# Ten GpSimd scatters leave the end of each edge pass and are issued in the dense stage, behind its first gathers

## The chip, the cores and the metric

The kernel runs on one core of one Trainium2 chip. The metric is the device time of one execution in microseconds (us). Three executions of the kernel before took 5719.15, 5727.08 and 5727.69 us, so their median is 5727.08 us. A fourth execution was profiled.

The core's engines run side by side, each with its own instruction stream: PE (matrix multiply), DVE (vector), ACT (scalar), POOL (GpSimd) and SP (which here only starts DMAs). They meet through semaphores, and at the end of every stage all five meet at a barrier.

## The reference

Four graph layers run one after the other on 6250 nodes with 64 features and 206250 directed edges, sorted by destination. Each layer gathers a row per edge, reduces the edges of one destination, and ends with a residual and a layer norm:

```
src, dst = cat([s, d, loop]), cat([d, s, loop]); sort both by dst      # 206250 edges
x = layernorm(x + L0(x, edge_attr_32))   # relu([x[src], x[dst], e] @ W1 + b1) @ W2 + b2, summed by dst
x = layernorm(x + L1(x, edge_attr_16))   # GATv2, 4 heads: softmax over the edges of a dst, batch norm, gelu
x = layernorm(x + L2(x))                 # GAT, 1 head, elu
x = layernorm(x + L3(x))                 # mean of x[src] by dst
```

The change touches layers L0 (named `mlp` in the kernel) and L1 (named `gatv2`, printed as `gatv` in the trace). L2 and L3 use other functions.

## The kernel before

For each of the two layers the program runs `edge_pass` and then `dense` (the loop over `layers[:2]` in `build`).

**The edge pass.** The edges are cut into 1612 tiles of 128, and seven tiles make a batch (231 batches). POOL issues one indirect DMA per tile (L507), which gathers the source rows of 128 edges from DRAM. PE and DVE make the message of each edge, and for each edge the running sum of its destination inside its tile. SP stores these rows to a DRAM table `sums_<layer>` (L409). A destination whose edges cross tiles needs what the earlier tiles hold. These carries are computed from the last row of every tile: the tail rows of the first 200 batches are loaded near the end of the pass (`load_tails`, from batch 216 on), scanned, and turned back into rows (`carried_rows`, in SBUF). ACT writes them there (L812) and raises `back_copied`. POOL scatters them to the DRAM table `carry_<layer>` with ten indirect DMAs (L514, `RA` = 10), each of 128 rows, after its last gather of the pass. SP, at the end of the pass, waits for the last stores to land.

**The barrier.** The pass is one `nc.Block()`, and its end (the trace gives it line L207) is a drain of each engine and a barrier of all five.

**The dense stage.** It handles the 49 blocks of 128 nodes. POOL's stream is written out by hand: in the `mlp` layer it first waits for `ranked` (DVE works out, for each node, the row of its last tile); then it fetches the first blocks of `sums_<layer>` with indirect DMAs (L1713): one block in `mlp` (`EARLY` = 1), eight in `gatv2` (`EARLY_SOFT` = 8); then it waits for the carries of the last 31 batches, which DVE, PE and ACT compute at the start of this stage (`back_copied`, from ACT L1787); then it scatters those in three indirect DMAs (L1722); then it fetches the remaining 48 or 41 blocks. SP waits until all 13 scatters have landed (`scattered`) and loads the carry table in seven pieces (L1680). DVE waits, chunk by chunk (eight blocks; in `gatv2` groups of three, two, one and one chunks), for the fetched blocks and the loaded carries (`arrived`), and adds them (L1928 in `mlp`, L1867 and on in `gatv2`). All that follows in the stage hangs on these sums.

Of the kernel before, what the change touches and what calls it, by code (L numbers as in the profile page):

```python
# [29 lines left out]
HEADS = 4  # L30
# [9 lines left out]
NTP = RB * P  # L40
# [3 lines left out]
NP = KP * P  # L44
# [11 lines left out]
RA = TA // P  # L56
# [90 lines left out]
def wait(eng, sem, count):  # L147

    if not isinstance(count, int) or count > 0:
        eng.wait_ge(sem, count)  # L150
# [29 lines left out]
    return S["masks"][:, :, :, :].rearrange("p r a e -> p (r a e)")[0:M, NTP:2 * NTP]  # L180


def tail_turns(groups, arrays):

    first = groups[0][0]
    return [(to, (rows, c), (n - first) * B, k, j0, min(512 // k, B - j0)) for to, rows in arrays
            for c, (n, k) in enumerate(groups) for j0 in range(0, B, 512 // k)]
# [10 lines left out]
def edge_pass(nc, L, S, hist):  # L198

    soft = L.heads > 0  # L200
# [6 lines left out]
    with ctx:  # L207
# [6 lines left out]
        def sem(name):  # L214
            return ctx.enter_context(nc.semaphore(f"{L.name}_{name}"))
# [72 lines left out]
        work, masks = (S[k] for k in ("work", "masks"))  # L288
        work = work[:, :, :].rearrange("p k f -> p (k f)")
        masks = masks[:, :, :, :].rearrange("p r a e -> p (r a e)")  # L290
# [4 lines left out]
        fade, gate = masks[0:M, 0:TA], area[0:M, 0:TA]  # L295
        tails = masks[:, 0:2 * B * L.row].rearrange("p (c b w) -> p c b w", c=2, b=B)
        wide = masks[:, NTP:NTP + 2 * B * M].rearrange("p (c b w) -> p c b w", c=2, b=B)
        place = work if soft else masks[:, NTP:2 * NTP]
        carried_rows = place[:, 0:RA * L.row].rearrange("p (r w) -> p r w", r=RA)
        turns = tail_turns(PASS_TAILS, [(tail_sums, tails)] + ([(tail_max, wide)] if soft else []))  # L300
        rows_back = [(a, r) for a in ((state, top) if soft else (state,)) for r in range(RA)]
        backs = [rows_back[k:k + 512 // M] for k in range(0, len(rows_back), 512 // M)]
# [9 lines left out]
        written = sem("written")  # L312
# [23 lines left out]
        back, back_copied, chain_t = sem("back"), sem("back_copied"), sem("chain_t")  # L336
# [47 lines left out]
        def _(sp):  # L384
# [68 lines left out]
            def load_steps(n):  # L453

                for h, (k, m) in enumerate(PORTIONS):
                    if n == LOAD_AT[h]:
                        sp.wait_ge(step_stored, 16)
                        if h:
                            sp.wait_ge(tiles_hot, h)
                            sp.wait_ge(groups_made, k)  # L460
                        sp.dma_start(tile_of[:, 0:m, :].rearrange("p b e -> p (b e)"),
                                     S["step_of"][k * P:(k + m) * P].unsqueeze(0).to_broadcast([P, m * P])
                                     ).then_inc(tiles_in, 16)
                    g = (n - LOAD_AT[h]) * LOADS
                    w = min(LOADS, m - g)
                    if g >= 0 and w > 0:
                        _, firsts = nc.values_load_multi_w_load_instructions(
                            first_tile[0:1, k + g:k + g + w], engines=[sp.engine], min_val=0, max_val=NTP - P,
                            skip_runtime_bounds_check_because="the least of a tile's number and the last window's")
                        for j, first in enumerate(firsts):  # L470
                            sp.dma_start(step_rows[:, g + j, :], S["tile_rows"][bass.ds(first, P), :]
                                         ).then_inc(rows_in, 16)
# [27 lines left out]
        @block.gpsimd  # L500
        def _(pool):
            for n in range(NB):
                b = Batch(0, n)
                wait(pool, z_made, b.used(1 if soft or n < GQ else GQ - 2))
                for j in range(b.tiles()):
                    t = n * B + j
                    pool.indirect_dma_start(  # L507
                        out=G[:, b.gq, j * L.gathered:(j + 1) * L.gathered], out_offset=None, in_=L.gather_table,
                        in_offset=bass.IndirectOffsetOnAxis(ap=S["src_cols"][:, t:t + 1], axis=0)
                    ).then_inc(gathered[b.gq], 16)  # L510
            pool.wait_ge(written, 16 * (4 + 2 * HEADS * hist))
            for r in range(RA):
                pool.wait_ge(back_copied, max(g + 1 for g, some in enumerate(backs) if any(row == r for _, row in some)))
                pool.indirect_dma_start(  # L514
                    out=S["C_" + L.name], out_offset=bass.IndirectOffsetOnAxis(ap=S["carry_row"][:, r:r + 1], axis=0),
                    in_=carried_rows[:, r, :], in_offset=None, bounds_check=NP - 1, oob_is_err=False
                ).then_inc(S["scattered"], 16)

        @block.vector
        def _(dve):  # L520
# [132 lines left out]
            def carry_tails(n):  # L653
                v, through = nc.vector, S["through"]
                if soft and n == turns_at:
                    dve.wait_ge(tails_in, 16 * len(PASS_TAILS))
                    for c, (_, k) in enumerate(PASS_TAILS):
                        last = widen(v, L, wide[0:k, c, :, :], tails[0:k, c, :, :])
                    last.then_inc(wide_made, 1)
# [921 lines left out]
def dense(nc, L, S, nxt):  # L1581
# [5 lines left out]
    soft = L.heads > 0  # L1587
    H, M, K = L.heads, L.msg, KN
    T, C = S["T_" + L.name], S["C_" + L.name]
    ctx = ExitStack()  # L1590
    with ctx:
        def sb(name, shape, dt=F32):
            return ctx.enter_context(nc.sbuf_tensor(f"{L.name}_d_{name}", shape, dt))

        def sem(name):
            return ctx.enter_context(nc.semaphore(f"{L.name}_d_{name}"))

        node_sums = sb("node_sums", [P, K * L.row])
        sums = node_sums[:, :].rearrange("p (k w) -> p k w", k=K)
        into = sb("into", [P, K, L.row])  # L1600
        (n_rest, k_rest), TR = TAIL_GROUPS[-1], NT - TA
        tails = sb("tails", [P, 1, B, L.row])
        tail_sums = sb("tail_sums", [M, TR])
# [18 lines left out]
        back, back_copied, ranked = sem("back"), sem("back_copied"), sem("ranked")  # L1622
        carry_in = [sem(f"carry_in{c}") for c in range(NCH)]
        fetched = [S[f"fetched{c}"] for c in range(NCH)]
        scattered = S["scattered"]
# [35 lines left out]

        Tv = T.rearrange("(n p b) w -> n p (b w)", p=P, b=B)
        turns = tail_turns(TAIL_GROUPS[-1:], [(tail_sums, tails)] + ([(tail_max, wide)] if soft else []))
        backs = [(a, RB - RA) for a in ((state, top) if soft else (state,))]

        def span(c):

            k, m = CHUNKS[c]
            return slice(k, min(k + m, K))
# [36 lines left out]
        @block.gpsimd  # L1706
        def _(pool):
            if L.name == "mlp":
                pool.wait_ge(ranked, 1)

            def fetch(blocks):
                for k in blocks:
                    pool.indirect_dma_start(  # L1713
                        out=node_sums[:, k * L.row:(k + 1) * L.row], out_offset=None, in_=T,
                        in_offset=bass.IndirectOffsetOnAxis(ap=S["last_row"][:, k:k + 1], axis=0)
                    ).then_inc(fetched[k // CHUNK], 16)

            early = EARLY_SOFT if soft else EARLY
            fetch(range(early))
            pool.wait_ge(back_copied, len(backs))  # L1720
            for r in range(RA, RB):
                pool.indirect_dma_start(  # L1722
                    out=C, out_offset=bass.IndirectOffsetOnAxis(ap=S["carry_row"][:, r:r + 1], axis=0),
                    in_=rows[:, r - RA, :], in_offset=None, bounds_check=NP - 1, oob_is_err=False
                ).then_inc(scattered, 16)
            fetch(range(early, K))
            for c in range(NCH):
                pool.wait_ge(fetched[c], 16 * (span(c).stop - span(c).start) * done)

        @block.tensor  # L1730
        def _(pe):
# [3 lines left out]
            for n, (_, (src, c), _, k, j0, m) in enumerate(turns):  # L1735
                if soft and src is wide:
                    pe.wait_ge(wide_made, 1)
                wait(pe, copied, n - 1)
                for j in range(m):
                    last = pe.transpose(ps[n % 2][0:M, j * k:(j + 1) * k], src[0:k, c, j0 + j, 0:M],  # L1740
                                        S["ident"][0:k, 0:k])
                last.then_inc(turned, 1)
# [30 lines left out]
        def _(act):  # L1773
            for n, (dst, _, t0, k, j0, m) in enumerate(turns):
                act.wait_ge(turned, n + 1)
                act.activation(
                    dst[:, t0:t0 + k * B].rearrange("f (n b) -> f b n", b=B)[:, j0:j0 + m, :],
                    ps[n % 2][0:M, 0:m * k].rearrange("f (b n) -> f b n", b=m), ACT.Copy
                ).then_inc(copied, 1)
# [1062 lines left out]
def build(nc, A, out):  # L2842
# [10 lines left out]
    with ctx:  # L2853
# [41 lines left out]
        for n, L in enumerate(layers[:2]):  # L2895
            if n:
                clear_semaphores(nc, numbers)
            edge_pass(nc, L, S, hist=(n == 0))
            dense(nc, L, S, layers[n + 1])
# [41 lines left out]
```

## Time and profile before

| what | value |
|---|---|
| three executions | 5719.15, 5727.08, 5727.69 us |
| the profiled execution | 5718.07 us; its span, first to last instruction, 5716.4 us |
| POOL busy | 4010.8 us, 70% of the span |
| PE busy | 4382.4 us, 77% |
| DVE busy | 3825.8 us, 67% |
| end of the `mlp` pass | at about 2160.8 us; dense stage until about 2265.7 us |
| end of the `gatv2` pass | at about 4317.4 us; dense stage until about 4469.9 us |

A busy share is an average over stages with different limits. The two stage borders and the two dense stages are short (about 105 and 152 us), so they are read by the timeline and by what each engine waited for, not by the shares. In a timeline row the first two numbers are the start and the duration, and the bracket at the end says how long the engine stood idle before it and what ended that. The duration of a POOL indirect DMA is that of the engine's own work on it, not the transfer's.

### The profile page before, as it was taken

Reading aid. Unit: us, or ns where it says so; the run is one execution under the profiler, and the core shown is the slowest. Engines: PE = TensorE matmul, PEld = TensorE weight load, DVE = VectorE, ACT = ScalarE, POOL = GpSimd, SP = SyncE. Lnnn points to the kernel's source line nnn. Section 1 sums busy time; section 2 is a strip of 40 time slices with the busy share of each in tenths; the row PEclk is TensorE's granted clock in tenths of the full one; section 3 lists DMA queues with packets and bytes.
Section 4 is the critical chain, followed back from the end, with each engine's and each line's share of the span. In section 5 each row is a group of like instructions: output and inputs, shape, how many; then the busy total and the mean of one; then the engine's idle time right before and its main releaser. Section 6 shows DMA issues by size and latency. Waiting matters only on the chain. (4 is left out here: it accounts for less than half of the span.)

```text
span 5716.4 us, 104783 instructions
## 1 busy us (share of the span) xinstructions
PE 4382.4 (77%) x33518; PEld 3294.7 (58%) x33518; DVE 3825.8 (67%) x7688; ACT 1945.5 (34%) x4445; POOL 4010.8 (70%) x4125
## 2 busy tenths in 40 slices
PE   5687877777877776677788778778773799999499
PEld 4566766666766664566666667657652322222299
DVE  4222766666666424688778778778665699999755
ACT  1111333333333112222222222222121499999501
POOL 4766777777777775777777777777774377877444
PEclk8555877777677655666666665665555799999799
DMA  6845666666666543555555555555541443443397
GB/s 161 169 134 149 193 186 180 185 181 178 182 180 180 156 133 81 138 153 154 155 159 155 151 162 158 153 154 156 148 129 42 129 131 122 130 126 103 128 360 291
DMA packets 897044, 902.75 MB, mean 158 GB/s; under 512 B 635823, under 2 KB 779479, under 8 KB 880372
## 3 DMA queue, kind: packets, MB, share of 16 engines
q1 hardware_dynamic: 568404, 708.29, 39.2%
q0 software_dynamic: 115488, 115.45, 10.3%
q10 hardware_dynamic: 212608, 72.31, 5.5%
q8 instruction: 274, 4.49, 0.3%
q14 instruction: 270, 2.21, 0.1%
HBM read 656.88 MB, written 239.54 MB: 157 GB/s over the span
## 5 line engine op out<-in xcount | busy, mean ns | idle before, releaser
L507 POOL DMA_INDIRECT mlp_G<-mlp_src,src_cols x1612 | 1528.1, 948 | 566.4 <-issue 484.7
L507 POOL DMA_INDIRECT gatv_G<-gatv_src,src_cols x1612 | 1527.9, 948 | 532.7 <-issue 487.3
L871 PE MATMUL gatv_z<-attr_w,gatv_attrT 112*128 112x448 f32 x462 | 395.6, 957 | 453.3 <-DVE gatv_msg L597 437.0
L553 DVE TENSOR_TENSOR mlp_zs<-mlp_z,mlp_G 128x448 f32<-128x448 f32 x231 | 143.9, 623 | 861.4 <-DMA mlp_G<-mlp_src,src_cols 657.1
L871 PE MATMUL mlp_z<-attr_w,mlp_attrT 128*128 128x256 f32 (+1 forms) x924 | 423.9, 554 | 312.1 <-DVE mlp_hot L526 240.3
L2205 POOL TENSOR_TENSOR keys<-src_lo,gsoft_ring 128x512 f32<-128x512 f32 (+1 forms) x448 | 504.5, 1132 | 184.5 <-ACT src_lo L2348 174.6
L2270 PE MATMUL gsoft_acc<-keys,masks 128*64 128x512 f32 (+1 forms) x1568 | 555.8, 616 | 80.7 <-DVE keys L2444 43.8
L911 PEld LDWEIGHTS gatv_sums<-gatv_msg,gatv_same 128*128 128x128 f32 x3234 | 584.6, 277 | 0.1
L911 PE MATMUL gatv_sums<-gatv_msg,gatv_same 128*128 128x68 f32 x3234 | 583.2, 357 | 0.0
L911 PE MATMUL mlp_sums<-mlp_zs,mlp_same 128*128 128x64 f32 x3234 | 558.1, 343 | 2.2 <-ACT mlp_out_rows L756 2.2
L2434 DVE SCALAR_TENSOR_TENSOR src_lo<-gsoft_above,gsoft_steep,work 128x512 f32<-128x512 f32 (+1 forms) x784 | 541.2, 726 | 23.2 <-ACT src_lo L2348 18.0
L911 PEld LDWEIGHTS mlp_sums<-mlp_zs,mlp_same 128*128 128x128 f32 x3234 | 533.7, 256 | 2.3 <-DVE mlp_same L539 2.3
L553 DVE TENSOR_TENSOR gatv_z<-gatv_z,gatv_G 128x448 f32<-128x448 f32 x231 | 145.8, 631 | 400.8 <-DMA gatv_G<-gatv_src,src_cols 400.5
L691 DVE TENSOR_TENSOR mlp_hots<-mlp_in_psum,src_lo 128x1024 bf16<-128x1024 bf16 x608 | 413.1, 679 | 0.0
L875 PEld LDWEIGHTS gatv_z<-gatv_win,gatv_hot 128*128 128x128 bf16 x4851 | 285.4, 129 | 214.7 <-issue 214.7
L768 ACT ACTIVATE mlp_zs<-mlp_zs 128x448 f32<-128x448 f32 x231 | 132.9, 576 | 792.9 <-DVE mlp_zs L553 743.6
L871 PEld LDWEIGHTS mlp_z<-attr_w,mlp_attrT 128*128 128x128 f32 (+1 forms) x924 | 201.8, 271 | 343.0 <-DVE mlp_hot L526 290.8
L871 PEld LDWEIGHTS gatv_z<-attr_w,gatv_attrT 112*128 112x128 f32 x462 | 109.2, 294 | 489.6 <-issue 488.2
L875 PEld LDWEIGHTS mlp_z<-mlp_win,mlp_hot 128*128 128x128 bf16 x4851 | 291.7, 121 | 94.1 <-issue 62.3
L2344 ACT ACTIVATE src_lo<-src_lo,gsoft_flat 128x512 f32<-128x512 f32 (+1 forms) x448 | 311.7, 696 | 83.3 <-DVE src_lo L2434 83.3
L2270 PEld LDWEIGHTS gsoft_acc<-keys,masks 128*64 128x64 f32 x1568 | 117.7, 137 | 342.1 <-POOL keys L2205 174.5
L948 PE MATMUL mlp_build_ps<-mlp_hots 128*128 128x49 bf16 x2432 | 197.6, 252 | 134.8 <-ACT masks L789 65.8
(481 smaller groups left out, 8799.3 us busy)
## 6 DMA issues: line engine op xcount, KB each, us to landing
mean_block<-blocks SPq DMA_DIRECT2D x62, 1568.0 KB
gsoft_ring<-blocks SPq DMA_DIRECT2D x105, 896.0 KB, 4.9
sums_gatv<-gatv_out_rows SPq DMA_DIRECT2D x231, 252.0 KB
mlp_rel<-rel_rows SPq DMA_DIRECT2D x116, 448.0 KB
gatv_rel<-rel_rows SPq DMA_DIRECT2D x116, 448.0 KB
sums_mlp<-mlp_out_rows SPq DMA_DIRECT2D x231, 224.0 KB
blocks<-masks SPq DMA_DIRECT2D x31, 1568.0 KB
blocks<-work SPq DMA_DIRECT2D x31, 1568.0 KB
```

The lines of the kernel that those rows point to most:

```text
L507: pool.indirect_dma_start(out=G[:, b.gq, j * L.gathered:(j + 1) * L.gathered], out_offset=None, in_=L.gather_table, in_offset=bass.Indirec ...
L553: nc.vector.tensor_tensor(total.rearrange("p (b w) -> p b w", w=w), made.rearrange("p (b w) -> p b w", w=w), Gv[:, b.gq, :, L.gathered - w ...
L691: last = nc.vector.tensor_tensor(hot_of[:, slot(b, k), :, :, :], bc(steps2_of[:, 0:w, :], 1, [P, OCTET // K2, w, K2]), bc(of_step[:, cols] ...
L768: act.activation(act_out[:, b.q, :], zs[:, b.q, :], ACT.Relu).then_inc(act_done, 1)
L871: pe.matmul(z[b.q % 2][:, t0 * w:(t0 + nt) * w], attrT[0:nt * ax, b.four, b.c % FOUR, g, :], S["attr_w"][ax][0:nt * ax, 0:nt * w], start=T ...
L875: last = pe.matmul(z[b.q % 2][:, j * w:(j + 1) * w], hot[:, b.q, j, :], win[:, b.q, j, part * w:(part + 1) * w], start=not ax and part == ...
L911: last = pe.matmul(sums[b.q % 2][:, j * L.msg:(j + 1) * L.msg], same[:, b.q, j, :], rhs, start=True, stop=True)
L948: last = pe.matmul(to[:, :, e], hot_src[:, slot(b, k), g, :, j], hot_key[:, slot(b, k), g, :, j], start=True, stop=True)
L2205: nc.gpsimd.tensor_tensor(by_half(heavy[:, n % W_SLOTS, 0:w], j), by_half(weight[:, k % E_SLOTS, 0:w], j), counts_of(m, u), ALU.mult).then ...
L2270: pe.matmul(acc[j % 2][side:side + D, 0:width(j)], H[:, h, 0:D], heavy[:, n % W_SLOTS, 0:width(j)], start=h < 2, stop=h >= KN - 2).then_in ...
L2344: act.activation(drop[:, n % T_SLOTS, 0:w], drop[:, n % T_SLOTS, 0:w], ACT.Relu, bias=flat[:, h:h + 1], scale=-1.0).then_inc(cut_made, 1)
L2434: v.scalar_tensor_tensor(out=drop[:, n % T_SLOTS, 0:w], in0=above[:, 0:w], scalar=steep[:, h:h + 1], in1=below[:, j % 2, 0:w], op0=ALU.add ...
```

## The change

The wait for `written`, the ten scatters and their waits for `back_copied` leave `edge_pass`. In `dense`, POOL issues the same ten scatters behind its first fetches (one in `mlp`, eight in `gatv2`), without a wait, since the barrier lies between. A small function names the place of the carried rows for both.

```
+def carried_in_pass(L, S):
+    if L.heads:
+        place = S["work"][:, :, :].rearrange("p k f -> p (k f)")
+    else:
+        place = S["masks"][:, :, :, :].rearrange("p r a e -> p (r a e)")[:, NTP:2 * NTP]
+    return place[:, 0:RA * L.row].rearrange("p (r w) -> p r w", r=RA)
...
 in edge_pass, gpsimd, behind the loop over the batches
-            pool.wait_ge(written, 16 * (4 + 2 * HEADS * hist))
-            for r in range(RA):
-                pool.wait_ge(back_copied, max(g + 1 for g, some in enumerate(backs) if any(row == r for _, row in some)))
-                pool.indirect_dma_start(
-                    out=S["C_" + L.name], out_offset=bass.IndirectOffsetOnAxis(ap=S["carry_row"][:, r:r + 1], axis=0),
-                    in_=carried_rows[:, r, :], in_offset=None, bounds_check=NP - 1, oob_is_err=False
-                ).then_inc(S["scattered"], 16)
...
 in dense, gpsimd
             early = EARLY_SOFT if soft else EARLY
             fetch(range(early))
+            for r in range(RA):
+                pool.indirect_dma_start(
+                    out=C, out_offset=bass.IndirectOffsetOnAxis(ap=S["carry_row"][:, r:r + 1], axis=0),
+                    in_=carried_rows[:, r, :], in_offset=None, bounds_check=NP - 1, oob_is_err=False
+                ).then_inc(scattered, 16)
             pool.wait_ge(back_copied, len(backs))
```

POOL's stream around the end of the `mlp` pass, before. The branch of L207 is the end of the pass, and the one of L1706 opens the dense stage behind the barrier:

```order
L507 DMA mlp_G<-mlp_src,src_cols 128x64 x1612
L514 DMA carry_mlp<-masks,carry_row 6400x64 x10
L207 UNCONDITIONAL_BRANCH
L1706 UNCONDITIONAL_BRANCH
L1713 DMA mlp_d_node_sums<-sums_mlp,last_row 128x64
L1722 DMA carry_mlp<-mlp_d_rows,carry_row 6400x64 x3
L1713 DMA mlp_d_node_sums<-sums_mlp,last_row 128x64 x48
```

The same place now (line numbers are some eight higher):

```order
L515 DMA mlp_G<-mlp_src,src_cols 128x64 x1612
L216 UNCONDITIONAL_BRANCH
L1708 UNCONDITIONAL_BRANCH
L1715 DMA mlp_d_node_sums<-sums_mlp,last_row 128x64
L1723 DMA carry_mlp<-masks,carry_row 6400x64 x10
L1729 DMA carry_mlp<-mlp_d_rows,carry_row 6400x64 x3
L1715 DMA mlp_d_node_sums<-sums_mlp,last_row 128x64 x48
```

The ten scatters now stand behind the barrier, between the one early fetch and the three scatters of the last rows, and 48 fetches are queued behind all of them. In the `gatv2` layer, before:

```order
L507 DMA gatv_G<-gatv_src,src_cols 128x64 x1612
L514 DMA carry_gatv<-work,carry_row 6400x72 x10
L207 UNCONDITIONAL_BRANCH
L1706 UNCONDITIONAL_BRANCH
L1713 DMA gatv_d_node_sums<-sums_gatv,last_row 128x72 x8
L1722 DMA carry_gatv<-gatv_d_rows,carry_row 6400x72 x3
L1713 DMA gatv_d_node_sums<-sums_gatv,last_row 128x72 x41
```

And now:

```order
L515 DMA gatv_G<-gatv_src,src_cols 128x64 x1612
L216 UNCONDITIONAL_BRANCH
L1708 UNCONDITIONAL_BRANCH
L1715 DMA gatv_d_node_sums<-sums_gatv,last_row 128x72 x8
L1723 DMA carry_gatv<-work,carry_row 6400x72 x10
L1729 DMA carry_gatv<-gatv_d_rows,carry_row 6400x72 x3
L1715 DMA gatv_d_node_sums<-sums_gatv,last_row 128x72 x41
```

Here eight fetches stand ahead of the moved scatters, and 41 behind. No other engine's stream is changed.

## Rows read from the trace of the kernel before

**Rows 1.** The page: its head and POOL's busy time
```profile
span 5716.4 us, 104783 instructions
PE 4382.4 (77%) x33518; PEld 3294.7 (58%) x33518; DVE 3825.8 (67%) x7688; ACT 1945.5 (34%) x4445; POOL 4010.8 (70%) x4125
```
**Rows 2.** Line L207, end of the mlp pass: ns, starts
```profile
L207 POOLq DRAIN  x1: 22066/22066/22066, 2138.5 to 2138.5; - x1
L207 PEldq DRAIN  x1: 3205/3205/3205, 2145.0 to 2145.0; - x1
L207 ACTq DRAIN  x1: 572/572/572, 2148.2 to 2148.2; - x1
L207 SPq DRAIN  x1: 68/68/68, 2151.3 to 2151.3; - x1
```
**Rows 3.** Line L207, end of the gatv2 pass
```profile
L207 POOLq DRAIN  x1: 16062/16062/16062, 4299.8 to 4299.8; - x1
L207 PEldq DRAIN  x1: 4075/4075/4075, 4310.2 to 4310.2; - x1
L207 SPq DRAIN  x1: 7/7/7, 4317.3 to 4317.3; - x1
```
**Rows 4.** Waits of SP's queue, whole span: us in total, times, longest
```profile
SPq L207 <- PEq L207: 9.6, 2, 9.4
```
**Rows 5.** Timeline around the end of the mlp pass
```profile
2140.07 0.94 POOL L507 DMA_INDIRECT mlp_G<-mlp_src,src_cols  x1 [0.30 <-issue]
2141.32 1.02 POOL L514 DMA_INDIRECT carry_mlp<-masks,carry_row  x1 [0.30 <-issue]
...
2152.88 0.97 POOL L514 DMA_INDIRECT carry_mlp<-masks,carry_row  x1 [0.30 <-issue]
2160.86 0.28 SPq L1676 DMA_DIRECT2D mlp_d_tails<-sums_mlp  x1
...
2166.25 0.98 POOL L1713 DMA_INDIRECT mlp_d_node_sums<-sums_mlp,last_row  x1 [12.40 <-DVE last_row L1384]
...
2168.82 0.99 POOL L1722 DMA_INDIRECT carry_mlp<-mlp_d_rows,carry_row  x1 [1.59 <-ACT mlp_d_rows L1787]
```
**Rows 6.** Timeline around the end of the gatv2 pass
```profile
4295.35 0.94 POOL L507 DMA_INDIRECT gatv_G<-gatv_src,src_cols  x1 [0.30 <-issue]
...
4308.15 0.97 POOL L514 DMA_INDIRECT carry_gatv<-work,carry_row  x1 [0.30 <-issue]
...
4317.49 0.25 SPq L1676 DMA_DIRECT2D gatv_d_tails<-sums_gatv  x1
...
4327.07 1.10 POOL L1713 DMA_INDIRECT gatv_d_node_sums<-sums_gatv,last_row  x1 [0.30 <-issue]
...
4327.97 3.40 DVE L1986 TENSOR_TENSOR gatv_d_shifted_x<-X,beta 128x3136 f32<-128x3136 f32 x1
...
4330.07 2.18 POOL L1722 DMA_INDIRECT carry_gatv<-gatv_d_rows,carry_row  x1 [1.90 <-ACT gatv_d_rows L1787]
4332.55 0.99 POOL L1722 DMA_INDIRECT carry_gatv<-gatv_d_rows,carry_row  x1 [0.30 <-issue]
```
**Rows 7.** Line L1713, who waited for it: us, times
```profile
  DVE gatv_d_carried_top L1867: 38.9, 3
  DVE work L1928: 21.0, 6
```
**Rows 8.** Timeline of DVE in the mlp dense stage
```profile
2184.12 0.69 DVE L1928 TENSOR_TENSOR work<-mlp_d_node_sums,mlp_d_into 128x512 f32<-128x512 f32 x1 [16.39 <-DMA mlp_d_node_sums<-sums_mlp,last_row]
...
2236.26 0.69 DVE L1928 TENSOR_TENSOR work<-mlp_d_node_sums,mlp_d_into 128x512 f32<-128x512 f32 x1 [0.40 <-DMA mlp_d_node_sums<-sums_mlp,last_row]
```
**Rows 9.** POOL's last fetch of the mlp dense stage, in the timeline
```profile
2234.74 0.95 POOL L1713 DMA_INDIRECT mlp_d_node_sums<-sums_mlp,last_row  x1 [0.30 <-issue]
```
**Rows 10.** Line L1591, end of the mlp dense stage
```profile
L1591 POOLq DRAIN  x1: 4293/4293/4293, 2238.1 to 2238.1; - x1
```
**Rows 11.** Timeline in the gatv2 dense stage, a vector operation and a fetch
```profile
4365.80 1.76 DVE L1895 TENSOR_TENSOR work<-work,bias 128x1536 f32<-128x1536 f32 x1
4366.82 1.56 POOL L1713 DMA_INDIRECT gatv_d_node_sums<-sums_gatv,last_row  x1 [0.30 <-issue]
```

More of the change, by code:

```diff
@@ L297, in edge_pass @@
         wide = masks[:, NTP:NTP + 2 * B * M].rearrange("p (c b w) -> p c b w", c=2, b=B)
-        place = work if soft else masks[:, NTP:2 * NTP]
-        carried_rows = place[:, 0:RA * L.row].rearrange("p (r w) -> p r w", r=RA)
+        carried_rows = carried_in_pass(L, S)
         turns = tail_turns(PASS_TAILS, [(tail_sums, tails)] + ([(tail_max, wide)] if soft else []))
@@ L1600, in dense @@
         into = sb("into", [P, K, L.row])
+        carried_rows = carried_in_pass(L, S)
         (n_rest, k_rest), TR = TAIL_GROUPS[-1], NT - TA
```

## The prediction

> **What bounds the kernel now.** The page's chain of waits ends after its first piece here, so I read the two places of the change by themselves: first the page's head, then the line of the pass end in both layers, then the timeline around it, and last who waits for POOL's fetches. The profiled execution took 5718.07 us, of which 5716.4 are its span and 1.7 lie outside it; POOL is busy in 70% of the span [rows 1], but an average over stages says nothing about two stage borders.
>
> At the end of the `mlp` pass all engines drain and meet. PE's drain ends at 2145.0 + 3.2 = 2148.2, ACT's at 2148.8, SP's at 2151.4. POOL's begins at 2138.5 and lasts 22.07 us, to 2160.57 [rows 2]. So POOL alone holds this barrier. SP waited for the barrier twice at this line, 9.4 us once and 9.6 - 9.4 = 0.2 the other time [rows 4]: the 9.4 are here, and the dense stage opens at 2160.86 [rows 5].
>
> At the end of the `gatv2` pass the order is another: POOL's drain ends at 4299.8 + 16.06 = 4315.86, SP's at 4317.3 [rows 3], and the dense stage opens at 4317.49 [rows 6]. Here SP, which waits for its last stores to land, is the last, and POOL's ten scatters are hidden behind PE's last matrix work (PE's drain ends at 4314.3) and that store.
>
> In both dense stages DVE waits for what POOL fetches: 21.0 us in six waits in `mlp`, 38.9 us in three in `gatv2` [rows 7]. In `mlp` the first of these is 16.39 us, and the sixth, at the sixth of seven chunks, is still 0.40 us [rows 8]. POOL's row of fetches has no gap but the 0.30 us between two DMAs. So a microsecond by which the whole row starts later is a microsecond by which the stage ends later.
>
> **What the change costs, part by part.**
>
> *Price of a scatter.* In the `mlp` pass the ten run from 2141.32 to 2152.88 + 0.97 = 2153.85 [rows 5]; with the 0.30 to the next, 12.83 us for ten, 1.28 each. They are POOL's own time on its descriptors, so they cost the same wherever POOL issues them. A gather has 2140.07 to 2141.32, 1.25 [rows 5]; that is the lower bound for one, 12.5 for ten. The upper bound is the case that each of them meets a large vector operation, as one did with 2.18 us [rows 6]; but DVE stands idle up to its first sum, 16.39 us in `mlp` [rows 8], so I take 12.83.
>
> *The pass end of `mlp`.* How long is POOL's drain behind its last DMA? It ended 2160.57 - 2153.85 = 6.7 us after the last scatter in `mlp`; 4315.86 - 4309.12 = 6.7 in `gatv2` [rows 3, 6]; and behind fetches, which are DMAs into SBUF, 2238.1 + 4.29 - (2234.74 + 0.95) = 6.7 as well [rows 9, 10]. With the scatters gone POOL's last DMA of the pass is the gather that ends at 2140.07 + 0.94 = 2141.01, and its drain ends near 2147.7. Then SP is the last, at 2151.4, 3.7 us behind POOL. What SP waits for then is what it waits for in `gatv2`, 0.2 us. The stage opens 9.4 - 0.2 = 9.2 us earlier.
>
> *The pass end of `gatv2`.* POOL would be ready at 4295.35 + 0.94 + 6.7 = 4303.0 instead of 4315.86, but SP is not earlier than 4317.3. Gain 0 (at most the 0.2 of SP's wait).
>
> *The dense stage of `mlp`.* All up to POOL's early fetch moves with the stage, 9.2 earlier: the fetch waits for DVE's `last_row` and starts at 2166.25 - 9.2 = 2157.05, and ends at 2158.03. Now the ten scatters: 2158.33 to 2171.16 with the gap behind them. Before, POOL began the three scatters of the last rows at 2168.82 [rows 5], after standing idle for 1.59 us for ACT's rows. Those rows are now ready at about 2159.6, under the moved scatters, so this idle time is used: 1.59 - 0.30 = 1.29 us of the ten are covered. Sum: -9.2 - 1.29 + 12.83 = +2.34 us at the first of the three. Behind it on POOL are three scatters and 48 fetches; behind the three scatters SP waits with seven loads of the carry table, and behind the fetches DVE. All of them are 2.3 us later, and by [rows 8] so is the end of the stage. The carry table is not the later of the two: DVE's waits stand under the name of the fetches.
>
> *The dense stage of `gatv2`.* It opens when it did. The eight fetches end at 4327.07 + 1.10 = 4328.17. Before, POOL then stood idle until 4330.07, 1.90 us, for ACT's rows, and its first scatter took 2.18 us instead of 0.99 [rows 6]: it ran beside DVE's 3.40 us operation L1986, which ends at 4331.37, and was done 0.88 us after it, at 4332.25. The same is seen elsewhere: a fetch begun at 4366.82 beside L1895 lasted 1.56 and was done 0.82 us after that operation's end at 4367.56 [rows 11]. So the first moved scatter will start at 4328.47, under the same operation, and will also be done at 4332.25: the idle time it should have used is lost in it. Behind it stand nine moved scatters and the three, where before there were two: ten more, +12.83 us. If it isn't held up, 1.90 - 0.30 = 1.60 of the ten are covered and it is +11.2. I take +12.83, since this very row shows the hold.
>
> The Trainium skill, "SBUF — State Buffer", section "Who interferes with whom", says that a vector operation with two inputs in SBUF gets in the way of a GpSimd instruction that reads SBUF, not of one that only writes, and infers that descriptor generation is of the second kind. By that the first moved scatter would not be held, which is the +11.2 above. The row with 2.18 us disagrees; these DMAs also read their column of row numbers (`carry_row`) from SBUF, which is the rule's other half.
>
> *Sum.* +2.34 + 12.83 = +15.2 us: 5718.07 + 15.2 = 5733.3 for an execution like the profiled one. The four executions of before lie on two levels, 5718.07 and 5719.15, and 5727.08 and 5727.69. From the median, 5727.08, it would be 5742.3; from the mean of the four, 5723.0, it would be 5738.2. I forecast 5740, slower by 0.27%. What a measurement of this kernel can tell from no change is about 0.2%, 11.4 us, so the effect is only a little over it.
>
> **The rivals.**
>
> *1. The barrier of `mlp` does not open earlier.* Some other wait takes the place of POOL's drain, for instance a drain that takes longer behind gathers, of which many are in flight, than behind scatters. For it: in this pass no drain behind gathers is shown. Against it: 6.7 us in all three places, and 3.7 us of room before it would decide. Then the dense stage of `mlp` pays 12.83 - 1.29 = 11.5, and the sum is 11.5 + 12.83 = +24.4: 5742.4, or 5751.4 from the median.
>
> *2. Not slower: POOL's fetches don't set the end of the dense stages, or a scatter costs POOL next to nothing there.* Then the 9.2 us at the barrier stay and nothing is paid: 5708.9, or 5717.9 from the median. For it: in `mlp` DVE's last waits are short, 0.40 us [rows 8], so DVE is nearly a bound of its own. It decides from the point where ten scatters fit under POOL's idle time and the gain: at a price c the sum is 10c - 1.29 - 9.2 in `mlp` and 10c - 1.60 in `gatv2`, zero at c = 0.60 us. Against it: the rows show 1.28, the same for ten in a row, and the first waits of DVE are 16.39 us in `mlp` and the larger part of 38.9 in `gatv2`. The gain of 9.2 alone would still be within 0.2%.
>
> The Trainium skill, "DMA: Bandwidth & Descriptors", section "Anatomy of one DMA — SWDGE (gpsimd) path", speaks for this rival: it gives some 50 ns for the dispatch, calls descriptor generation small, and says that many descriptors can be emitted before the cost shows. An estimate by it is 0.5 us for ten scatters, under the idle times, and so -9.2 us. The trace disagrees: 0.97 us and 0.30 between two, for a DMA of 128 rows.
>
> *3. The first scatter of `gatv2` isn't held by L1986.* +2.34 + 11.2 = +13.6: 5731.6, or 5740.7. For it: the hold rests on a few rows. Against it: [rows 6, 11].
>
> **How the numbers follow.** Forecast (+15.2): 0.72; with the two levels of before, I give 0.57 of that to slower by over 0.2% and 0.15 to within 0.2%. Rival 1: 0.06, slower. Rival 2: 0.15, of it 0.09 within 0.2% and 0.06 faster (if `gatv2` should gain as well). Rival 3: 0.07, of it 0.03 slower and 0.04 within. Together: slower 0.66, same 0.28, faster 0.06. The range: its lower end takes the lower level of before and half of the cost (5718 + 7 = 5725), so that most of rival 2 is left out; its upper end takes the higher level with rival 1 (5751.4). I take 5725 to 5752.
>
> **What would show it.** In the changed kernel's profile: SP's waits at the pass end are about 0.2 us in both layers; POOL's drain in the `mlp` pass ends near 2148, ahead of SP's; the `mlp` dense stage opens near 2151.7 and the first of the three scatters starts near 2171.2; in `gatv2` the first moved scatter lasts about 3.8 us, and the first of the three starts near 4332.55 + 9 x 1.28 + 2.34 = 4346.4 (the held scatter with its gap, nine more, and the shift from `mlp`). POOL no longer stands idle for ACT's rows in either. DVE's first waits for the fetches grow by the shift. It would be wrong if DVE's last waits in `mlp` vanish, if the barrier opens at 2160.8 again, or if a scatter behind the barrier takes another time than 1.28 us.

## The result, and the profile after

The changed kernel takes 5731.0 us (median of 20 executions, 5720.22 to 5741.34), the kernel before 5720.68 us (20 executions, 5714.35 to 5729.86). The ratio is 1.0019 with a 95% interval of 1.0013 to 1.0025, which is +10.9 us (7.4 to 14.3): slower, as forecast, in the range, and a hair inside the 0.2% that the prediction took as the border to no change. With twenty executions of each the interval is clear of zero, so that border was wider than it had to be.

The profiled execution took 5724.99 us, 6.9 more than that of before. The page's head and busy times, beside [rows 1]:

```profile
span 5723.3 us, 104781 instructions
PE 4381.2 (77%) x33518; PEld 3290.7 (57%) x33518; DVE 3828.7 (67%) x7688; ACT 1945.0 (34%) x4445; POOL 4016.3 (70%) x4125
```

The shares say nothing, as before. What the change did stands at the two borders. First the end of the `mlp` pass (line L216 now: nanoseconds, then start), beside [rows 2]:

```profile
L216 POOLq DRAIN  x1: 20894/20894/20894, 2120.5 to 2120.5; - x1
L216 PEldq DRAIN  x1: 3112/3112/3112, 2139.5 to 2139.5; - x1
L216 ACTq DRAIN  x1: 572/572/572, 2142.7 to 2142.7; - x1
L216 SPq DRAIN  x1: 67/67/67, 2145.8 to 2145.8; - x1
```

And SP's waits at that line over the whole span (total, times, longest), beside [rows 4]:

```profile
SPq L216 <- PEq L216: 0.4, 2, 0.2
```

POOL's drain now ends at 2120.5 + 20.89 = 2141.4, before PE's (2142.6) and SP's (2145.9). SP's 9.4 us at the barrier are gone. Since the whole pass was shorter in this execution, the gain is read against PE: from the end of PE's drain to SP's first load of the dense stage it was 2160.86 - 2148.2 = 12.7 us [rows 2, 5], and is 2146.10 - 2142.6 = 3.5 us in the next fence. That is 9.2 us, the forecast's figure.

The timeline of POOL around the `mlp` dense stage (start, duration, what; in brackets the idle time before it and what ended that), with SP's first load and DVE's first and sixth sum, beside [rows 5, 8]:

```profile
2134.55 0.94 POOL L515 DMA_INDIRECT mlp_G<-mlp_src,src_cols  x1 [0.30 <-issue]
2146.10 0.28 SPq L1678 DMA_DIRECT2D mlp_d_tails<-sums_mlp  x1
2151.50 0.94 POOL L1715 DMA_INDIRECT mlp_d_node_sums<-sums_mlp,last_row  x1 [16.01 <-DVE last_row L1385]
2152.75 1.02 POOL L1723 DMA_INDIRECT carry_mlp<-masks,carry_row  x1 [0.31 <-issue]
...
2164.30 0.97 POOL L1723 DMA_INDIRECT carry_mlp<-masks,carry_row  x1 [0.30 <-issue]
2165.58 0.97 POOL L1729 DMA_INDIRECT carry_mlp<-mlp_d_rows,carry_row  x1 [0.30 <-issue]
...
2180.73 0.70 DVE L1935 TENSOR_TENSOR work<-mlp_d_node_sums,mlp_d_into 128x512 f32<-128x512 f32 x1 [27.54 <-DMA mlp_d_node_sums<-sums_mlp,last_row]
...
2232.99 0.69 DVE L1935 TENSOR_TENSOR work<-mlp_d_node_sums,mlp_d_into 128x512 f32<-128x512 f32 x1 [0.58 <-DMA mlp_d_node_sums<-sums_mlp,last_row]
```

The ten scatters take 2165.58 - 2152.75 = 12.83 us behind the barrier, exactly as long as ahead of it. The first of the three follows with no idle time but the 0.30. Counted from SP's drain it starts at 19.8 us, before at 2168.82 - 2151.3 = 17.5: 2.3 us later. DVE's first sum is at 34.9 instead of 32.8 us, its sixth at 87.2 instead of 85.0. The shift of some 2 us runs through the stage.

The end of the `gatv2` pass, beside [rows 3]:

```profile
L216 POOLq DRAIN  x1: 10958/10958/10958, 4284.6 to 4284.6; - x1
L216 PEldq DRAIN  x1: 4075/4075/4075, 4303.6 to 4303.6; - x1
L216 SPq DRAIN  x1: 7/7/7, 4310.6 to 4310.6; - x1
```

POOL is ready at 4295.6, 15 us ahead of SP, and nothing comes of it: PE's drain ends at 4307.7, and from there to SP's it is 2.9 us, before 4317.3 - 4314.3 = 3.0. DVE's first sum of that stage in the kernel before:

```profile
4356.56 0.26 DVE L1867 TENSOR_TENSOR gatv_d_carried_top<-gatv_d_into,spans 128x96 f32<-128x96 f32 x1 [25.20 <-DMA gatv_d_node_sums<-sums_gatv,last_row]
```

The timeline behind the barrier in the changed kernel, beside [rows 6]:

```profile
4320.50 0.97 POOL L1715 DMA_INDIRECT gatv_d_node_sums<-sums_gatv,last_row  x1 [0.30 <-issue]
...
4321.57 3.40 DVE L1993 TENSOR_TENSOR gatv_d_shifted_x<-X,beta 128x3136 f32<-128x3136 f32 x1
...
4321.78 4.07 POOL L1723 DMA_INDIRECT carry_gatv<-work,carry_row  x1 [0.30 <-issue]
...
4326.15 0.99 POOL L1723 DMA_INDIRECT carry_gatv<-work,carry_row  x1 [0.30 <-issue]
...
4337.66 0.97 POOL L1729 DMA_INDIRECT carry_gatv<-gatv_d_rows,carry_row  x1 [0.30 <-issue]
...
4362.97 0.26 DVE L1874 TENSOR_TENSOR gatv_d_carried_top<-gatv_d_into,spans 128x96 f32<-128x96 f32 x1 [38.01 <-DMA gatv_d_node_sums<-sums_gatv,last_row]
```

The first moved scatter meets the 3.40 us vector operation, lasts 4.07 us and is done at 4325.85, 0.88 us after that operation's end at 4324.97, the same 0.88 as in [rows 6]. DVE's first sum starts 52.4 us after SP's drain; before it was at 4356.56, 39.3 us behind: 13.1 later. Who waited for POOL's fetches, beside [rows 7]:

```profile
  DVE gatv_d_carried_top L1874: 51.8, 3
  DVE work L1935: 32.4, 6
```

51.8 - 38.9 = 12.9 us more in `gatv2`; the other two of its three waits are as long as they were. In `mlp` 11.4 more, which is the 9.2 that the barrier gave and the 2 that are lost.

### The profile page after: what moved, and what is told of

The parts are those of the page before. It is cut to its first block and busy times, and to the rows that moved or that the text cites. A ratio compares the mean times of both kernels' runs of the same rounds, so it can differ in the third digit from the quotient of the medians.

```text
span 5723.3 us, 104781 instructions
## 1 busy us (share of the span) xinstructions
PE 4381.2 (77%) x33518; PEld 3290.7 (57%) x33518; DVE 3828.7 (67%) x7688; ACT 1945.0 (34%) x4445; POOL 4016.3 (70%) x4125
## 3 DMA queue, kind: packets, MB, share of 16 engines
q1 hardware_dynamic: 568404, 708.29, 39.4%
## 5 line engine op out<-in xcount | busy, mean ns | idle before, releaser
L912 PEld LDWEIGHTS gatv_sums<-gatv_msg,gatv_same 128*128 128x128 f32 x3234 | 596.2, 282 | 0.1
L912 PE MATMUL gatv_sums<-gatv_msg,gatv_same 128*128 128x68 f32 x3234 | 594.8, 362 | 0.0
L912 PE MATMUL mlp_sums<-mlp_zs,mlp_same 128*128 128x64 f32 x3234 | 543.2, 336 | 2.0 <-ACT mlp_out_rows L757 2.0
L912 PEld LDWEIGHTS mlp_sums<-mlp_zs,mlp_same 128*128 128x128 f32 x3234 | 519.2, 250 | 2.2 <-DVE mlp_same L540 2.2
```

What stands on the lines that cost most here:

```text
L912: last = pe.matmul(sums[b.q % 2][:, j * L.msg:(j + 1) * L.msg], same[:, b.q, j, :], rhs, start=True, stop=True)
```

## The experiments

All stage times come from the starts of SP's drains at the ends of passes and dense stages, one profiled execution each (us):

| kernel | end of mlp pass | mlp dense | gatv2 pass | gatv2 dense | rest |
|---|---|---|---|---|---|
| before | 2151.3 | 114.3 | 2051.7 | 152.4 | 1246.7 |
| before again (e6) | 2149.0 | 115.1 | 2057.4 | 154.4 | 1246.5 |
| changed | 2145.8 | 116.4 | 2048.4 | 166.0 | 1246.7 |
| changed again (e0) | 2145.1 | 116.9 | 2051.6 | 164.6 | 1248.5 |
| moved in mlp only (e1) | 2149.9 | 116.9 | 2054.2 | 152.2 | 1245.6 |
| moved in gatv2 only (e2) | 2142.9 | 115.2 | 2055.4 | 163.8 | 1244.6 |
| the twenty left out (e3) | 2149.4 | 104.7 | 2048.6 | 152.4 | 1246.7 |
| mlp split 3 and 7 (e4) | 2149.1 | 109.5 | 2054.5 | 154.3 | 1247.3 |
| mlp ten ahead (e5) | 2154.4 | 112.4 | 2053.4 | 152.6 | 1246.6 |
| vector operation early (e7) | 2151.1 | 116.9 | 2052.9 | 166.8 | 1247.6 |

A dense column runs from SP's drain at the end of the pass to SP's drain at the end of the stage. In `before`, e6 and e2 POOL held the `mlp` barrier for 9.4 us behind SP's drain, so these 9.4 stand in the `mlp` dense column.

**e0: the changed kernel again**, on the chip of e1 to e3.

> The changed kernel once more, to see whether the local sum of its first profile comes again. Theory (stages): the mlp dense stage, from the end of SP's drain in the pass to SP's drain at the stage's end, is 2.1 us longer than the 114.3 of before (2151.3 to 2265.6), the gatv2 one 13.5 us longer than its 152.4 (4317.3 to 4469.7); the two edge passes are the same code up to their last gather and differ only by the spread of executions, so the whole is +15.6 us, ratio 1.0027. Rival (passes): the two passes were 5.5 and 3.3 us shorter in the first profile of the changed kernel because of the change; then they are again 3 to 6 us shorter each than in a profile of before, and the ratio is about 1.0012 to 1.0019.

Measured: 5727.17 us against 5713.4 of before, ratio 1.0022 (1.0013 to 1.0031), +12.6 us (7.4 to 17.7). So the effect stands in a second set of runs, where the kernel before takes 5713.4 instead of 5720.68 us. The interval holds the theory's 1.0027 and the rival's 1.0012 to 1.0019 alike and doesn't part them. In the stages, against the first profile of before, the `mlp` dense one is 2.6 us longer (forecast 2.1) and the `gatv2` one 12.2 (forecast 13.5); the passes are 6.2 and 0.1 us shorter, so the rival's 3 to 6 us in each don't come again. The first moved scatter of `gatv2` lasts 3.77 us here:

```profile
4324.62 3.77 POOL L1723 DMA_INDIRECT carry_gatv<-work,carry_row  x1 [0.30 <-issue]
```

**e1: the move in `mlp` alone.** In the pass the ten scatters come back for `gatv2` (`soft`), with their waits (the one for `written` stands in both layers again, here and in e2, e4 and e5).

```
+            for r in range(RA if soft else 0):      # in edge_pass, behind the gathers, as before
...
-            for r in range(RA):                     # in dense, behind the first fetches
+            for r in range(0 if soft else RA):
```

> Only the mlp layer's ten scatters are moved; in gatv2 they stay at the end of the pass. Theory (stages): the barrier gives 9.2 us and the dense stage takes 11.4 back, +2.2 us, ratio 1.0004. Rival (barrier doesn't open earlier): +11.5, 1.0020. Rival (scatters cost nothing in the dense stage): -9.2, 0.9984.

Measured: 5712.62 against 5713.4, ratio 0.9998 (0.9989 to 1.0007), -1.1 us (-6.3 to +4.0). The forecast's +2.34 lies in the interval, and so does zero; the two rivals' +11.5 and -9.2 lie outside it. In the trace SP's waits at the pass ends are 0.2 us at most, and the dense stage has 116.9 us. Over the executions of the table it is 116.8 on the mean where the scatters stand behind the fetch (changed, e0, e1, e7) and 114.9 where they stand as before (before, e6, e2): +1.9 us.

**e2: the move in `gatv2` alone.**

```
+            for r in range(0 if soft else RA):      # in edge_pass
...
-            for r in range(RA):                     # in dense
+            for r in range(RA if soft else 0):
```

> Only the gatv2 layer's ten scatters are moved; in mlp they stay at the end of the pass. Theory (stages): nothing is gained at the barrier and the dense stage is 13.1 to 13.5 us longer, ratio 1.0023; SP waits 9.4 us at the mlp barrier as before. Rival (scatters cost nothing in the dense stage, or POOL's row of fetches is no bound there): 0, ratio 1.0000.

Measured: 5731.3 against 5713.4, ratio 1.0031 (1.0020 to 1.0041), +17.7 us (11.4 to 23.4). The forecast's 1.0023 lies in the interval, the rival's 1.0000 far outside. SP's waits at the pass ends:

```profile
SPq L216 <- PEq L216: 9.5, 2, 9.4
```

The timeline of the `gatv2` dense stage, DVE's operation and POOL's first moved scatter:

```profile
4324.02 3.40 DVE L2000 TENSOR_TENSOR gatv_d_shifted_x<-X,beta 128x3136 f32<-128x3136 f32 x1
4324.52 3.78 POOL L1730 DMA_INDIRECT carry_gatv<-work,carry_row  x1 [0.30 <-issue]
```

The 9.4 us at the `mlp` barrier are back, so the scatters at that place make them; and the loss is `gatv2`'s. By the dense stages it is 164.8 (changed, e0, e2) against 153.2 (before, e6, e1, e4, e5): +11.6 us.

**e3: neither place has the scatters**, and SP waits for three instead of 13.

```
-            sp.wait_ge(scattered, 16 * RB * done)
+            sp.wait_ge(scattered, 16 * (RB - RA) * done)
...
-            for r in range(RA):
-                pool.indirect_dma_start(...)        # the ten, in dense
```

> The twenty scatters of carried rows are left out altogether (the carry tables keep zeros for those rows, so the sums of nodes whose edges cross tiles miss a part), and SP waits for three scatters per layer instead of thirteen. It measures what the scatters cost where before had them. Theory (stages): -9.2 us at the mlp barrier and 0 in gatv2, where they were hidden, ratio 0.9984; against the changed kernel -24.8 us. Rival (scatters cost nothing where the change puts them): the changed kernel and this one take the same time.

Measured: 5703.77 against 5713.4, ratio 0.9981 (0.9972 to 0.9990), -10.9 us (-16.0 to -5.7); the forecast was 0.9984. Against the changed kernel of e0 it is 5703.77 - 5727.17 = -23.4 us (forecast -24.8), where the rival had no difference. POOL's row in the two dense stages:

```profile
2155.13 0.94 POOL L1715 DMA_INDIRECT mlp_d_node_sums<-sums_mlp,last_row  x1 [16.02 <-DVE last_row L1385]
2157.59 1.01 POOL L1724 DMA_INDIRECT carry_mlp<-mlp_d_rows,carry_row  x1 [1.51 <-ACT mlp_d_rows L1789]
...
4315.80 2.17 POOL L1724 DMA_INDIRECT carry_gatv<-gatv_d_rows,carry_row  x1 [2.20 <-ACT gatv_d_rows L1789]
```

Without the ten, POOL stands idle again for ACT's rows in both stages (1.51 and 2.20 us), and the scatter beside the vector operation is held as in [rows 6]. The `mlp` dense stage falls by 10.2 us against 114.9; the `gatv2` one stays (152.4 against 153.2). So the kernel before pays for ten of its twenty scatters, about 10 us, and has the ten of `gatv2` for nothing. No other place for the scatters can be expected to give more than leaving them out does.

**e4: in `mlp` three scatters stay in the pass, seven go to the head of the dense stage**, ahead of the fetch, where POOL waits for DVE anyway. `gatv2` is as before.

```
+            for r in range(RA if soft else 3):      # in edge_pass
...
         def _(pool):                                # in dense, ahead of the wait for `ranked`
+            for r in range(RA if soft else 3, RA):
+                pool.indirect_dma_start(...)
...
-            for r in range(RA):                     # behind the first fetches
-                pool.indirect_dma_start(...)
```

> gatv2 as before. In mlp three of the ten scatters stay at the end of the pass and seven stand at the head of the dense stage, ahead of POOL's wait for ranked. Theory (stages): the three end 3.8 us after the last gather, POOL's drain 6.7 later, some 0.2 us after SP's, so the barrier opens about 9.0 us earlier than in before; the seven (9.0 us) run while DVE still works out the rows of the fetch, which takes 5 us from the opening; the first of the three last scatters starts about 6.2 us earlier than in before, counted from the last gather of the pass; ratio 0.9989 against before, some 21 us below the changed kernel. Rival (what the moved scatters cost is a price of the place behind the barrier, not of POOL's order): as the mlp half of the change, 1.0000 to 1.0004.

Measured: 5715.46 against 5722.16, ratio 0.9987 (0.9978 to 0.9995), -7.4 us (-12.6 to -2.9). The forecast's 0.9989 lies in the interval, the rival's 1.0000 to 1.0004 doesn't. It beats the kernel before, and so the changed one too, which is slower than that. The timeline of POOL, and DVE's first and fourth sum:

```profile
2137.82 0.94 POOL L515 DMA_INDIRECT mlp_G<-mlp_src,src_cols  x1 [0.30 <-issue]
2139.07 1.02 POOL L522 DMA_INDIRECT carry_mlp<-masks,carry_row  x1 [0.30 <-issue]
...
2150.08 0.97 POOL L1718 DMA_INDIRECT carry_mlp<-masks,carry_row  x1 [7.41 <-POOLq L216]
...
2159.33 0.99 POOL L1727 DMA_INDIRECT mlp_d_node_sums<-sums_mlp,last_row  x1 [0.30 <-issue]
2160.62 0.99 POOL L1736 DMA_INDIRECT carry_mlp<-mlp_d_rows,carry_row  x1 [0.30 <-issue]
...
2175.86 0.69 DVE L1942 TENSOR_TENSOR work<-mlp_d_node_sums,mlp_d_into 128x512 f32<-128x512 f32 x1 [19.59 <-DMA mlp_d_node_sums<-sums_mlp,last_row]
...
2206.77 0.68 DVE L1942 TENSOR_TENSOR work<-mlp_d_node_sums,mlp_d_into 128x512 f32<-128x512 f32 x1
```

From the last gather to the first of the three it is 22.8 us, before 2168.82 - 2140.07 = 28.75 [rows 5]: 5.95 earlier. DVE's first sum is 32.8 - 26.8 = 6.0 earlier against SP's drain, and of these the stage keeps 114.9 - 109.5 = 5.4. From the fourth sum on DVE no longer waits for a fetch. That is no sign that POOL's row has stopped to count: in e2 and e6, with POOL's row where it was before, the fourth and fifth sums don't wait either, and in e3, with POOL 9.3 us earlier, the second to fifth all do. From DVE's first sum to SP's drain at the end of the stage it is 81.3 to 82.7 us in all ten executions (82.7 here and in e2), so what the first sum gains or loses reaches the end of the stage within that spread.

**e5: all ten at the head of the `mlp` dense stage**, `gatv2` as before. As e4 with 0 in place of the 3.

> gatv2 as before. In mlp all ten scatters stand at the head of the dense stage, ahead of the wait for ranked and of the early fetch, instead of behind it. Theory (stages): the barrier opens 9.2 us earlier, POOL starts some 0.7 us after it, the ten and the early fetch take 14.1, so the first of the three last scatters starts about 2.5 us earlier than in before and 4.8 us earlier than with the ten behind the early fetch; ratio 0.9995. Rival (the order on POOL behind the barrier plays no part): as the mlp half of the change, 1.0000 to 1.0004.

Measured: 5717.47 against 5722.16, ratio 0.9992 (0.9983 to 1.0001), -4.6 us (-9.7 to +0.6), so no clear difference by itself: the forecast's 0.9995 lies in the interval, and so does the rival's 1.0000. The rows decide. POOL's row:

```profile
2143.12 0.94 POOL L515 DMA_INDIRECT mlp_G<-mlp_src,src_cols  x1 [0.30 <-issue]
2155.42 1.02 POOL L1718 DMA_INDIRECT carry_mlp<-masks,carry_row  x1 [11.36 <-POOLq L216]
...
2168.59 0.99 POOL L1727 DMA_INDIRECT mlp_d_node_sums<-sums_mlp,last_row  x1 [0.30 <-issue]
2169.88 0.99 POOL L1736 DMA_INDIRECT carry_mlp<-mlp_d_rows,carry_row  x1 [0.30 <-issue]
```

The first of the three comes 26.8 us after the last gather, 2.0 earlier than before (forecast 2.5) and 4.3 earlier than in the changed kernel, where it is 31.0 (forecast 4.8); the stage is 2.5 shorter than before. The same ten scatters cost 4.4 us less than behind the fetch (112.4 against 116.8). POOL's idle time ahead of its fetch is 16.01 us in the changed kernel; 11.36 of it pass here before the first scatter starts behind the barrier, so 16.01 - 11.36 = 4.65 are left for scatters to fill.

**e6: the kernel before once more**, profiled on the chip of e4, e5 and e7.

> The kernel before once more, to see by how much the stages of one and the same program differ. Theory (spread): each edge pass differs by 3 to 8 us from the first profile, the two dense stages by less than 1 us from 114.3 and 152.4 us. Rival (the passes are shorter with the change): the passes come within 2 us of the first profile of before, 2151.3 and 2051.7 us.

Measured: 5724.08 us, one execution. Beside the first trace of the same program its passes differ by -2.3 and +5.7 us and its dense stages by +0.8 and +2.0. The theory was half right (3 to 8 us in each pass, under 1 in each dense stage), the rival (within 2 us in both passes) wrong in both. That is what one profiled pair can be off by, stage for stage.

**e7: the changed kernel with the vector operation at the head of the `gatv2` dense stage**, so that POOL's first fetch meets it and not the first moved scatter.

```
+            if L.name == "gatv2":                   # at the head of DVE's stream in dense
+                chain(v.tensor_tensor(shifted_x[:, :, :], X[:, 0:K, :], bc(S["beta"][:, :], 1, [P, K, D]), ALU.add))
...
             if L.name == "gatv2":
-                chain(v.tensor_tensor(shifted_x[:, :, :], X[:, 0:K, :], bc(S["beta"][:, :], 1, [P, K, D]), ALU.add))
                 batch_norm()
```

> The changed kernel, with DVE's 3.40 us operation shifted_x in gatv2 issued at the head of the dense stage instead of behind its scan. Theory (a POOL DMA begun under a large vector operation ends 0.8 to 0.9 us after it): the first moved scatter of gatv2 lasts about 1.0 us instead of 3.8 to 4.1, and instead one of the first eight fetches lasts some 3 us; the first of the three last scatters starts within 1 us of where it does now, counted from the opening of the stage. Rival (the first scatter behind fetches is slow for a reason of its own): it still lasts 3.8 us.

Measured: 5737.01 us, one execution, too few to time the move; it is read by its rows, and they came as the theory had them. DVE's operation and POOL's row:

```profile
4321.22 3.42 DVE L1981 TENSOR_TENSOR gatv_d_shifted_x<-X,beta 128x3136 f32<-128x3136 f32 x1 [8.14 <-PEq L216]
4321.83 3.64 POOL L1715 DMA_INDIRECT gatv_d_node_sums<-sums_gatv,last_row  x1 [21.80 <-POOLq L216]
4325.77 1.04 POOL L1715 DMA_INDIRECT gatv_d_node_sums<-sums_gatv,last_row  x1 [0.30 <-issue]
...
4334.81 1.00 POOL L1723 DMA_INDIRECT carry_gatv<-work,carry_row  x1 [0.30 <-issue]
...
4347.63 0.97 POOL L1729 DMA_INDIRECT carry_gatv<-gatv_d_rows,carry_row  x1 [0.30 <-issue]
```

The hold goes with the vector operation: now the first fetch lasts 3.64 us and is done 0.83 after it, and the first moved scatter lasts 1.00. The first of the three starts 4347.63 - 4320.9 = 26.7 us behind SP's drain, in the changed kernel 4337.66 - 4310.6 = 27.1. The hold costs POOL about the same at either place, so this move gains nothing.

## Why the prediction came out right

**The barrier of `mlp`** (-9.2): right, 9.2 against PE's drain. Rival 1, a longer drain behind gathers, fell: POOL's drain ended 2141.4 - 2135.5 = 5.9 us after the last gather, shorter than the 6.7 taken from three other places, and SP's 0.2 us decides. (The 6.7 was no constant: behind the last fetch of a dense stage the drain ends 6.0 to 8.1 us later over the ten executions. The 3.7 us of room covered that.)

**The price of a scatter** (1.28): right to the hundredth, 12.83 for ten. Rival 2, scatters that cost nothing behind the barrier, fell with it, and with e2. The Trainium skill, "DMA: Bandwidth & Descriptors", section "Anatomy of one DMA — SWDGE (gpsimd) path", whose small price would have made the change a gain, is not borne out for DMAs of 128 rows each: they cost 1.28 us each here. The other half of rival 2, that POOL's fetches don't set the end of the `mlp` stage, fell too: the first sum comes 9.5 us earlier in e3 and 2.0 later where the scatters were moved, and the time from it to the end stays within 81.3 to 82.7 us. The prediction's sign for that half, that DVE's last waits vanish, was a bad one: the sixth sum waits 0.58 us in the changed kernel and not at all in e0, e1 and e7, whose stages are as long.

**The cover in `mlp`** (1.29 of idle time used): right. The idle time is 0.30 in the changed kernel, and 1.51 again in e3. Result of the three steps: +2.34 forecast, +2.3 at the first of the three, +1.9 at the end of the stage.

**The cover in `gatv2`** (none, since the first scatter is held): right. Rival 3 fell three times, with 4.07, 3.77 and 3.78 us, and e7 moves the hold with the operation. The Trainium skill, "SBUF — State Buffer", section "Who interferes with whom", infers that descriptor generation needs the write interface, of which such an operation takes nothing; that would have left both the scatter and, in e7, the fetch alone. Each took over 3.6 us. The Trainium skill's rule there for GpSimd instructions that read SBUF would allow the hold; whether the reading of the row numbers is what is held, no run here shows.

**The size.** It was a little high. The term that measured less is the 12.83 of `gatv2`. DVE's first sum, from SP's drain, is at 39.3, 39.7, 39.1, 39.4 and 39.2 us in before, e6, e1, e4 and e5, and at 52.4, 51.9 and 52.0 in the changed kernel, e0 and e2: +12.7, as forecast. From there to the end of the stage the executions need 111.9 to 114.9 us, the five as before 113.8 on the mean, the three moved 112.7, and that makes +11.6 at the end. Where the scatters stand can hardly be the reason: e6 and before, one program, are themselves 1.6 apart there, and e7, with the scatters moved, needs 114.8. SP's wait for its last store of the stage, 9.3 to 11.5 us over the ten executions, is part of this spread. With `mlp` the stages give +1.9 + 11.6 = +13.5 us, and by DVE's first sums it is +2.0 + 12.7 = +14.7; the timed runs give 10.9 (7.4 to 14.3) and 12.6 (7.4 to 17.7), and e1 and e2 add up to 16.6. The forecast's 15.2 is above the first of these intervals and inside the second. How much of the 3 to 4 us by which the two timings fall short of the forecast is real can't be told from these runs. (Two sums of the prediction are off by a little: rival 3's is +13.5, not +13.6, and half of the cost is 7.6, not 7. Neither matters here.)

**The base.** 5740 was 9.0 too high: 4.9 by the effect (10.3 between the medians), and 4.1 by the base, 5724.8 where 20 executions give 5720.7. The reading of "two levels" from four executions was wrong: the twenty lie scattered from 5714.35 to 5729.86 with no gap of over 2.2 us, and the table shows where such a spread can come from, edge passes that differ by up to 11.5 (`mlp`) and 9.0 us (`gatv2`). It was this step that gave "slower by over 0.2%" 0.66 against 0.28; the measured 0.19% lies on the border.

**A rival that came up with the result** was that passes without the scatters are shorter: of the pair's +6.9 us, the passes make -5.5 and -3.3, the dense stages +2.1 and +13.6. For `mlp` it fell: the shortest pass of all, 2142.9, is e2's, which has its scatters as before, and e7, without any, has 2151.1; in the changed kernel the last gather was 5.5 us earlier (2134.55 against 2140.07), so the gain arose before any scatter's place. In `gatv2` the five passes without scatters are 2.8 us shorter on the mean than the five with them (2051.4 against 2054.2, each group spread over 6 to 7). That too arose ahead of the scatters' place: from the last gather to SP's drain it is 21.8 to 22.0 us in all ten executions. Five against five with such a spread don't show that the change makes it, and nothing here shows how it could; but it would be about what the timed runs lack, so this end stays open.

## What to carry to other kernels

Work that one queue issues at a stage's end costs only what it holds up at the barrier; before moving it, read which engine's drain ends last there, for each layer by itself: here it was POOL in one and SP in the other. Behind the barrier the same work delays everything that is queued behind it, so it pays only in a place where that queue waits anyway, and only as much of it as fits there. A change of some 10 us in a kernel whose passes vary by as much is read from rows inside the stage, counted from the barrier, and not from one pair of spans.

## What the runs showed of the hardware that had not been expected

- How far the hold goes. [rows 6, 11] had shown DMAs of 2.18 and 1.56 us; begun earlier in the large vector operation, a fetch into SBUF takes 3.64 us instead of 0.94 (e7) and is done 0.83 us after that operation, a scatter out of SBUF 0.88 after it. What a held DMA loses depends on how much of the operation is left when it starts: 4.07, 3.77, 2.18 us.
- POOL's drain ends 5.9 to 6.0 us after the last gather at all eleven pass ends that have no scatters behind the gathers, but 6.7 after the ten scatters at both pass ends of the kernel before.
- Two executions of one program differ by several us in passes that nothing in it tells apart: 2149.0 and 2151.3 us to the end of the `mlp` pass, 2057.4 and 2051.7 in the `gatv2` pass (e6 and before).
